# Quantised feed-forward: the gate-up product on GpSimd from a ScalarE copy of up, divisions one chunk behind

## What was changed

ScalarE copies the up half out of PSUM into `u_sb` after each Silu. GpSimd multiplies `g_sb` and `u_sb`, and does the division of chunk j - 1 behind the product of chunk j. Within step 1, the division of x stands between the two. TensorE's gate and up matmuls wait for ScalarE's copy instead of for the product. VectorE has no product any more; it finds the top of chunk j before it clamps chunk j - 1, and clamps and rescales x in step 2 instead of step 1.

```diff
--- before.py
+++ after.py
@@ -2112,6 +2112,7 @@
             xq = sb("xq", [P, D], BF16)
             xqT = sb("xqT", [P, 2, KC, P], BF16)
             g_sb = sb("g_sb", [P, 2, 512], F32)
+            u_sb = sb("u_sb", [P, 2, 512], F32)
             inner = sb("inner", [P, 2, 512], F32)
             fine = sb("fine", [P, 3, 512], F32)
             q8 = sb("q8", [P, 3, 512], F8)
@@ -2198,26 +2199,42 @@
                     nc.gpsimd.tensor_tensor(fine[:, a, :].rearrange("p (b e) -> p b e", e=MXB),
                                             src.rearrange("p (b e) -> p b e", e=MXB), wide, ALU.mult).then_inc(sems["divided"], 1)
 
-                def steps(n, u, twice_before=True, after=True):
+                def product(n, j):
+                    wait(pool, i_step["divided"], n * NJ + j - 1)
+                    pool.wait_ge(gated, n * NJ + j + 1)
+                    nc.gpsimd.tensor_tensor(inner[:, j % 2, :], g_sb[:, j % 2, :], u_sb[:, j % 2, :],
+                                            ALU.mult).then_inc(inner_ready, 1)
+
+                def divide_chunk(n, j):
+                    divide(inner[:, j % 2, :], j % 2, i_step, n * NJ + j)
+
+                def steps(n, u, before=True, twice_before=True, after=True):
+
                     for j in range(NJ):
-                        divide(inner[:, j % 2, :], j % 2, i_step, n * NJ + j)
-                        if j == 0 and after:
+                        product(n, j)
+                        if j == 1 and after:
                             divide(x_sb[:, 1 - u, :], 2, x_step, n + 1)
-                        if j == 1 and twice_before:
+                        if j:
+                            divide_chunk(n, j - 1)
+                        elif before:
+                            divide_chunk(n - 1, NJ - 1)
+                        if j == 2 and twice_before:
                             root(n - 2)
 
                 def root(n):
                     pool.wait_ge(var_ready, n + 1)
                     nc.gpsimd.tensor_tensor(rstd[:, :], veps[:, :], c.half[:, 0:1], ALU.pow).then_inc(rstd_ready, 1)
 
+                pool.sem_inc(inner_ready, 2)
                 divide(x_sb[:, 0, :], 2, x_step, 0)
-                steps(0, 0, twice_before=False)
+                steps(0, 0, before=False, twice_before=False)
                 steps(1, 1, twice_before=False)
                 with pool.Fori(1, N // 2 - 1) as i:
                     steps(i * 2, 0)
                     steps(i * 2 + 1, 1)
                 steps(N - 2, 0)
                 steps(N - 1, 1, after=False)
+                divide_chunk(N - 1, NJ - 1)
                 root(N - 2)
                 root(N - 1)
 
@@ -2235,7 +2252,7 @@
                     s = n * NJ + j
                     if j == 0:
                         pe.wait_ge(x_copied, n + 2)
-                    pe.wait_ge(inner_ready, s + 1)
+                    wait(pe, gated, s - 1)
                     for a in range(2):
                         for k in range(KC):
                             w = wT[:, 16 * a + 4 * j:16 * a + 4 * j + 4, k, :]
@@ -2302,7 +2319,8 @@
                     s = n * NJ + j
                     act.wait_ge(gu_full, s + 1)
                     act.wait_ge(inner_ready, s + 1)
-                    nc.scalar.activation(g_sb[:, j % 2, :], gu_ps[:, j % 2, 0, :], ACT.Silu).then_inc(gated, 1)
+                    nc.scalar.activation(g_sb[:, j % 2, :], gu_ps[:, j % 2, 0, :], ACT.Silu)
+                    nc.scalar.activation(u_sb[:, j % 2, :], gu_ps[:, j % 2, 1, :], ACT.Copy).then_inc(gated, 1)
 
                 def copy_i(n, j):
                     s = n * NJ + j
@@ -2335,7 +2353,6 @@
             def _(dve):
                 dve.sem_inc(summed, 2)
                 dve.sem_inc(x_quant, 2)
-                dve.sem_inc(inner_ready, 2)
 
 
 
@@ -2413,15 +2430,11 @@
                     x_next, x_next_but_one = (2, x_step, n + 1), (2, x_step, n + 2)
                     for j in range(NJ):
                         chunk, s = (j % 2, i_step, n * NJ + j), n * NJ + j
-                        dve.wait_ge(gated, s + 1)
-                        nc.vector.tensor_tensor(inner[:, j % 2, :], g_sb[:, j % 2, :], gu_ps[:, j % 2, 1, :],
-                                                ALU.mult).then_inc(inner_ready, 1)
                         last = (n, j - 1) if j else (n - 1, NJ - 1)
-                        if j or before:
-                            clamp_chunk(*last)
                         dve.wait_ge(inner_ready, s + 3)
                         find_top(inner[:, j % 2, :], *chunk)
                         if j or before:
+                            clamp_chunk(*last)
                             rescale_chunk(*last)
                         mask(*chunk)
                         if j == 3 and twice_after:
@@ -2429,7 +2442,7 @@
                             find_top(x_sb[:, u, :], *x_next_but_one)
                         if j == 0 and after:
                             invert(*x_next)
-                        if j == 1 and after:
+                        if j == 2 and after:
                             clamp(*x_next)
                         if j == 3 and twice_before:
                             normalise(n - 2)
```

## What the kernel has to compute

```python
def _quantize_mx(x, ebits, mfrac, emax_elem, max_norm):      # blocks of 32
    xb = x.reshape(shp[:-1] + (shp[-1] // BLOCK, BLOCK))
    amax = jnp.max(jnp.abs(xb), axis=-1, keepdims=True)
    sexp = jnp.floor(jnp.log2(jnp.where(amax == 0, 1.0, amax))) - emax_elem
    scale = jnp.exp2(jnp.clip(sexp, -SCALE_EMAX, SCALE_EMAX))
    return (_quantize_elem(xb / scale, ebits, mfrac, max_norm) * scale).reshape(shp)

def _mx_linear(x, w):
    return jnp.einsum('bsh,oh->bso', _q_act(x), _q_w(w))
gate = _mx_linear(x, w_gate)
up = _mx_linear(x, w_up)
inter = jax.nn.silu(gate) * up
return _mx_linear(inter, w_down)
...
x = _layernorm(x + _L1_ffn_ref(x, L1_ffn_w_gate, L1_ffn_w_up, L1_ffn_w_down), axis=-1)
```

## Where the time went without the edit

| | |
|---|---|
| time, median of 3 runs | 2666.41 us (2663.12 to 2669.14) |
| the profiled execution: its time, its span | 2663.2 us, 2661.5 us |
| busy over the span: PE, DVE, ACT, POOL | 80%, 65%, 26%, 45% |
| last stage, 2500 to 2540 us: PE, DVE, ACT, POOL busy | 29.73, 36.47, 11.92, 13.11 of 40.00 us |
| granted TensorE clock there | 1.00 |
| waits, 2391 to 2650 us: DVE clamp for POOL's division | 24.8 us, 36 times |
| PE's gate and up matmuls for DVE's product | 25.1 us, 28 times |

### One profiled run, no edit

One profiled execution on the slowest core, in us unless ns is written; L12 is line 12 of the kernel. 1 busy time (PEld: TensorE's weight loads), 2 busy tenths in 40 slices (PEclk: granted clock), 3 DMA queues, 4 the chain that ended last, 5 costly groups with the idle time before them and its releaser, 6 DMA issues. The chain is left out here.

```text
span 2661.5 us, 45753 instructions
## 1 busy us (share of the span) xinstructions
PE 2141.1 (80%) x14866; PEld 1715.8 (64%) x14867; DVE 1737.9 (65%) x3652; ACT 694.5 (26%) x2151; POOL 1199.1 (45%) x1596
## 2 busy tenths in 40 slices
PE   7999986777699999699987058887588998957776
PEld 6777755777688998688986036665377777633332
DVE  4666665997777667444343557878456666638987
ACT  3333331220311111121211023333233333323332
POOL 2434345996355555434241625555234344413333
PEclk9999987996899999899998568888699999889998
DMA  4213125652634333434322721010211110031111
GB/s 143 72 64 112 69 111 143 131 128 76 209 103 123 102 101 122 139 123 130 119 99 91 203 96 33 32 39 32 95 59 46 32 49 31 25 131 36 47 47 40
DMA packets 117086, 238.37 MB, mean 90 GB/s; under 512 B 12704, under 2 KB 33824, under 8 KB 114944
## 3 DMA queue, kind: packets, MB, share of 16 engines
q1 hardware_dynamic: 97920, 180.56, 20.6%
q0 software_dynamic: 9856, 39.85, 4.7%
q10 hardware_dynamic: 9216, 16.78, 3.1%
HBM read 160.97 MB, written 76.19 MB: 89 GB/s over the span
## 5 line engine op out<-in xcount | busy, mean ns | idle before, releaser
L92 PE MATMUL moes_gu_ps<-moes_xT_hi,moes_wu_hi 128*128 128x256 f32 x704 | 202.3, 287 | 7.8 <-DVE moes_wd_lo L1691 7.8
L412 POOL TENSOR_SCALAR mha_p_sb<-mha_p_sb,mha_rsum 128x128 f32<-128x128 f32 (+1 forms) x256 | 104.0, 425 | 220.9 <-DVE mha_rsum L774 220.8
L93 PE MATMUL moes_gu_ps<-moes_xT_lo,moes_wu_hi 128*128 128x256 f32 x704 | 202.0, 287 | 0.0
L94 PE MATMUL moes_gu_ps<-moes_xT_hi,moes_wu_lo 128*128 128x256 f32 x704 | 201.8, 287 | 0.0
L412 POOL TENSOR_SCALAR cross_p_sb<-cross_p_sb,cross_rsum 128x256 f32<-128x256 f32 x256 | 117.7, 478 | 177.6 <-DVE cross_rsum L774 177.6
L412 POOL TENSOR_SCALAR gqa_p_sb<-gqa_p_sb,gqa_rsum 128x128 f32<-128x128 f32 (+1 forms) x256 | 112.3, 439 | 141.1 <-DVE gqa_rsum L774 126.0
L668 ACT ACTIVATE cross_p_sb<-cross_s_ps,cross_nmax 128x256 f32<-128x256 f32 x256 | 117.8, 472 | 218.6 <-DVE cross_nmax L768 218.5
L92 PE MATMUL moee_gu_ps<-moee_xT_hi,moee_w_hi 128*128 128x256 f32 x504 | 147.8, 293 | 27.7 <-issue 27.7
L668 ACT ACTIVATE mha_p_sb<-mha_s_ps,mha_nmax 128x128 f32<-128x128 f32 (+1 forms) x256 | 104.2, 419 | 205.3 <-DVE mha_nmax L765 205.3
L668 ACT ACTIVATE gqa_p_sb<-gqa_s_ps,gqa_nmax 128x128 f32<-128x128 f32 (+1 forms) x256 | 104.1, 419 | 181.3 <-DVE gqa_nmax L765 181.3
L93 PE MATMUL moee_gu_ps<-moee_xT_lo,moee_w_hi 128*128 128x256 f32 x504 | 146.9, 292 | 0.0
(11 more groups left out here) (471 smaller groups left out, 7083.1 us busy)
## 6 DMA issues: line engine op xcount, KB each, us to landing
moee_wraw<-in_moe_experts POOLq DMA_DIRECT2D x24, 768.0 KB, 5.2
sorted_x<-mha_zeros SPq DMA_DIRECT2D x16, 1024.0 KB, 7.9
moes_mx_w<-in_mx_weights SPq DMA_DIRECT2D x48, 256.0 KB, 2.7
moee_x_sb<-sorted_x SPq DMA_DIRECT2D x22, 512.0 KB, 3.9
sorted_y<-moee_o_sb SPq DMA_DIRECT2D x21, 512.0 KB, 3.0
moes_stage<-in_moe_shared SPq DMA_DIRECT2D x11, 768.0 KB, 4.2
convb_strip_hi<-strips ACTq DMA_DIRECT2D x32, 256.0 KB, 3.7
convb_strip_lo<-strips ACTq DMA_DIRECT2D x32, 256.0 KB, 4.2
```

The lines of the kernel that those rows point to most:

```text
L92: nc.tensor.matmul(out, lhs[0], rhs[0], start=first, stop=False)
L93: nc.tensor.matmul(out, lhs[0], rhs[1], start=False, stop=False)
L94: return nc.tensor.matmul(out, lhs[1], rhs[0], start=False, stop=last)
L412: last = nc.gpsimd.tensor_scalar(p, p, rsum[:, u % 2, a, tt:tt + 1], out_scale, ALU.mult, ALU.mult)
```

## Expected

The prediction took a loop through VectorE and GpSimd to bound the last stage: 7.2 us after x's rescale plus 11.3 makes 18.5 us a tile, 2.1 more, 34 us over 16 tiles. It forecast 2698 us, range 2672 to 2724.

## On the chip

Run time went up by 2.6%.

| | time, median | ratio to the kernel before, 95% interval |
|---|---|---|
| kernel before | 2667.77 us (2663.12 to 2671.20) | |
| changed kernel | 2733.33 us (2731.11 to 2743.83) | 1.0255 [1.0223, 1.0286] |

The change costs 66 us. All of it lies in the last stage: in the profiled executions the start of the first rescale of x is at 2384.7 us in both kernels, and that of the sixteenth at 2625.5 us before and at 2692.3 us after, 66.8 us later. In the middle of the stage a row tile takes 20.5 us instead of 16.4. The first three tiles of the kernel before were shorter (12.6, 15.9 and 15.9 us, against 20.0, 20.6 and 20.7 after). No engine is full: TensorE is busy about 25.8 of 40 us, VectorE 28.7, GpSimd 21.2.

The account below looks back on a forecast made before the run.

Parts of the forecast that it names:

- no engine is full and a loop sets the time: Last stage: a row tile's period, 16.37 us, is set by a loop through VectorE and GpSimd, not a full engine.
- 0.6 us a step leave the loop with VectorE's product: Last stage's loop: with the product off VectorE, about 0.6 us a step leaves, 2.4 us a tile.
- the shadow of the division: VectorE's product ran during GpSimd's 1.05 us division, with about 0.7 us of waiting afterwards; find-top now fills that time.
- the clamps would be held by the product: VectorE beside GpSimd's product: some 0.9 us more for clamps of one or two steps a tile and x's clamp.
- The row of the held clamp in the kernel before: Profile row cited for the hold: a clamp that met a GpSimd operation took 1.14 us instead of 0.43.
- The three stretches up to the rescale of x: Other steps of a tile, up to the following rescale of x: 4.4 + 4.0 + 2.9 = 11.3 us.
- the late x makes a new chain: x's rescale moves one step later; the next clamp can only come 7.2 us after that rescale.
- the terms that the prediction named: From x's rescale to next clamp: 3.3 us to Silu, Silu 0.6, copy 0.6, product 1.3, division 1.05; given as 7.2.
- The way to a faster kernel that the prediction named: Clamps and products don't hold each other up, PE feeds the product early: tile 14.5 us, kernel 2636 us; faster 0.12.

## Review

### Why the prediction was right in direction and too small in size

**The main cause.** Two things together make the loss. The larger is that the next tile's x is clamped and rescaled one step later, while the way from it to the next clamp has become longer by ScalarE's copy and GpSimd's product and is run in part at TensorE's lower clock. The other is that the product on GpSimd reads SBUF while VectorE's rescale takes two inputs from SBUF, and the rescale stands until the product is done: 1.52 us instead of 0.68, in three of four steps a tile, on the loop that sets the time. With x alone put back into its old step the kernel took 2703.66 us instead of 2733.33, 29.7 us less. With the product alone replaced by an operation of the same length that only writes (a fill with a constant), it took 2720.32 us, 13.0 us less, and the rescale 0.69 us. With both edits it took 2669.69 us, equal to the kernel before (2669.79 us in the same comparison). The two don't simply add: what each is worth depends on the other, 29.7 or 50.6 us for the late x and 13.0 or 34.0 us for the kind of the operation. The fill held other instructions a little, so its figures may be too low for the held rescale.

The Trainium skill, page "SBUF — State Buffer", section "Who interferes with whom", says that a VectorE instruction with two SBUF inputs contends with a GpSimd instruction that reads SBUF and not with one that only writes. By that, the trace agrees: 1.52 us under the product, 0.69 us under the fill. The same section lets a single-input operation in a two-port mode contend with any GpSimd operation and `tensor_reduce` with none. The mask's 0.48 us and more under the fill, instead of 0.17, would agree with it if the mask ran in such a mode, which no run shows; the find-top's unchanged 0.68 us beside a product agrees.

**That no engine is full and a loop sets the time: right.** TensorE was busy 25.8 of 40 us and VectorE 28.7 in the changed kernel. A tile's clamps follow each other as a chain through VectorE and GpSimd, before and after.

**That 0.6 us a step leave the loop with VectorE's product: too much.** The find-top did fill the shadow of the division. But it had stood between clamp and rescale, which in the kernel before started 0.94 us apart (2500.20 and 2501.14); without it the rescale, which needs the clamp's output, still starts 0.57 us after the clamp (2583.03 and 2583.60 in the changed kernel). So 0.37 us leave it. What came back was larger. The rescale of the kernel before:

```profile
2501.14 0.68 DVE L2371 TENSOR_TENSOR mxf_iq<-mxf_q,mxf_scale 128x512 bf16<-128x512 fp8e4 x1
```

**That the clamps would be held by the product: in the main the wrong instruction.** The prediction gave some 0.9 us to one or two clamps a tile and to the clamp of x. In the middle of the stage every clamp started ahead of the product, if only by 0.01 us, and kept its 0.43 us; one product a tile yielded (1.54 us instead of 1.26). Only in the six places where the product had started 0.07 us earlier was the clamp held (1.48 us), and there the rescale behind it was not. In the middle of the stage it was the rescale that was held, 0.84 us or more in each of three steps a tile. The row of the held clamp in the kernel before was read rightly: there the division had started 0.19 us ahead of it. Which of the two starts first, and whether another VectorE operation might be held, was not asked. The three stretches up to the rescale of x came to 4.73, 3.95 and 3.38 us, 12.1 us together where 11.3 were forecast: 0.8 us a tile, for the held rescales and the too large saving together. That this term came so near is luck, since another instruction paid it.

**That the late x makes a new chain: right, but too short.** The prediction gave the way from the end of the rescale of x through TensorE, Silu, copy, product and division to the next clamp 7.2 us; it took 8.4 us (2590.36 to 2598.78). It took 3.3 us to the start of Silu from the kernel before, where TensorE had waited only 1.8 us and kept its full clock. After 6.9 us without work TensorE ran at 1.2 GHz at first (granted clock 0.50 for 2.6 us), and those 3.3 us became 4.8. That is the missed term, 1.5 us of clock. The rest of the way, 3.9 us by the forecast, took 3.6: the terms that the prediction named, 3.3, 0.6, 0.6, 1.3 and 1.05, add up to 6.85 us and not to 7.2, and this excess hid 0.3 us of the miss. When TensorE's other work of that step was put ahead of its wait for x, the gate product started 1.2 us earlier and ran 1.2 us longer at the lower clock: 2739.98 us, no gain.

The Trainium skill, page "TensorE: Matmul & The Clock Gate", section "Wait — 56ns, not 53.3ns?", puts the start-to-start time of 512-column matmuls at 426.7 ns for the lower clock and about 215.7 ns for the full one. By that, eight take 3.41 us at the lower clock as an estimate; the trace agrees with 3.40 us.

**The sum.** Forecast were 18.5 us a tile, 34 us for 16 tiles. What was missed is 0.8 us in the three stretches with the held rescales and 1.2 us on the way from x to the next clamp (1.5 us of clock less 0.3), 2.0 us a tile, 32 us for 16: 66 us together, as measured. That it comes out so closely is in part chance: the first three tiles lost 17.0 us, where three times 4.1 would be 12.3. The way to a faster kernel that the prediction named asked that clamps and products don't hold each other up; in the middle of the stage one product a tile was held by a clamp, and three rescales by products.

### What to carry to other kernels

Before an operation goes to GpSimd, list the VectorE instructions that will run beside it, and ask of each how many inputs it takes from SBUF: here a multiply with two of them stood until GpSimd's product was over, while a reduction with one did not, and VectorE's own product, with one input in PSUM, never took more than 0.689 us in the kernel before. Moving 0.68 us off VectorE is no gain if the new owner then holds 0.84 us of what stays there.

A piece of the next tile that is moved one step later is free only as long as the way from it to its consumer has slack; count that way with the new operations in it, and with TensorE at half clock if its wait becomes much longer than before.

### What was not expected of the hardware

- Which of two colliding instructions yields was decided by some hundredths of a microsecond. With starts at 2583.03 (clamp) and 2583.04 us (product) the clamp kept its 0.43 us and the product took 1.54 us; with starts at 2397.58 (product) and 2397.65 us (clamp) the product kept its 1.26 us and the clamp took 1.48 us.
- Even a mask of 16 elements a partition took longer beside a GpSimd operation that only writes: 0.48 to 0.50 us instead of 0.17, and up to 1.25 us.
- The same wait did not always leave the same clock. In the kernel before TensorE waited 1.8 us for x in nearly every tile, and its granted clock from 2500 to 2540 us was 1.00. With x put back into its old step it waited 2.88 us; after that the clock was 1.00 in one tile (from 2572.4 us) and 0.61 over 2.2 us in the tile before it (from 2553.8 us). The waits of 4.0 and 6.9 us in the kernels with the product on GpSimd and the late x were followed by 1.4 and 2.6 us at 0.50. Putting TensorE's other work ahead of its wait for x did not end the gate product earlier: it ended 4.8 us after the rescale of x either way.
